# Group 0's FFN behind one attention group instead of two, in a gated cross-attention block on one core

## The chip, the cores and the metric

One NeuronCore of a Trainium2 chip. The time is device microseconds of one execution. Three runs of the kernel before gave 398.0 us in the median (397.19 to 398.45).

## The reference, cut to what matters

x is 4 x 1024 x 256, the context 4 x 64 x 256, 16 heads of 16, eight experts with an inner width of 1024, all float32.

```python
x = x + tanh(g_x) * xattn(layernorm(x), ctx, ctx, mask, Wq, bq, Wk, bk, Wv, bv, Wo, bo)
x = x + tanh(g_f) * ffn(layernorm(x), w1, b1, w2, b2)
# xattn: softmax(where(mask == 0, -1e9, q k^T / 4)) v, then Wo; mask is one row of 64
# ffn: expert e takes tokens e*256.. of the flattened order: gelu(x w1[e]^T + b1[e]) w2[e]^T + b2[e]
```

In the host's layout a group e holds 128 positions of each of the four batches, 512 tokens in four tiles of 128.

## The kernel before, in words

The work is cut in eight groups (E). A group's attention is: statistics of x (VectorE), powers (GpSimd), scaling (ScalarE, `scaled`), transposes (`x_transposed`), a high and a low part of the transposed x (`x_hi` on ScalarE, `x_lo` on VectorE; a product of float32 is made of three float32r passes, `passes`), `queries`, and then for each tile t `scores`, `maxima` and `shift` (VectorE), `exps` (ScalarE), `prob_transposed`, `prob_out` (ScalarE), `weighted_values` and `normalise` (VectorE: a reciprocal and a multiplication). After the four tiles come `o_hi`, `o_lo`, `out_projection` and `residual`. A group's FFN is: statistics again, `scaled(g, 1)`, `f_transposed`, `f_hi`, `f_lo`, eight chunks of `hidden` with `gelu`, `h_hi` (ScalarE) and `h_lo` (VectorE), four tiles of `ffn_out`, each with a `final` addition on VectorE, and a store. GpSimd splits the two weight matrices of each group into high and low parts (`split_w1`, `split_w2`) out of one buffer `w_raw`, which SyncE loads again only when the split before is done; it also adds the biases (`add_bo`, `add_b2`).

Each engine has its list written out by hand, and semaphores with counted values tie the lists together. There is a ramp (attention of group 0 and group 1, the queries of group 2), then rounds: round e has the FFN of group e, the attention of group e+2, the out projection and second normalisation of group e+1 and the queries of group e+3 (`iteration(e, a, g, n, core, more)`, a = e+1, g = e+2, n = e+3). Rounds 0 to 4 are a loop on each engine (`Fori(0, E - 3)`), rounds 5 and 6 are written out with less in them, and the FFN of group 7 ends the program.

PSUM has eight banks, in four pairs: score_ps, trans_ps, hid_ps, attn_ps. Score tiles use two pairs at a time (`score_banks`: score and trans; `side_banks`: score and hid). Hidden chunks rotate over hid_ps and attn_ps, y uses the two hid_ps banks in turn, weighted values the two attn_ps banks in turn.

At the start, small products on TensorE (L416, L417) count the mask; from them VectorE makes `gsel`, with which TensorE gathers the context (L422); the keys come from L439, the context is transposed (L429), and values are made (L452). Group 0's x is loaded as one transfer on ScalarE's queue (L679), all else on SyncE's.

## Time and profile before

| | |
|---|---|
| median of three runs | 398.0 us |
| the profiled execution, own time | 397.29 us |
| its span, first to last instruction | 395.6 us |
| busy: TensorE / VectorE / ScalarE / GpSimd | 90% / 71% / 60% / 53% |
| mean granted TensorE clock | 0.978 |
| read from HBM, written | 23.65 MB, 4.19 MB |

The own time is 1.7 us over the span: what lies ahead of the first and behind the last instruction. A matrix product's busy time overlaps that of its neighbours, so a share near 100% means a full queue and not a peak. The granted clock is a share of 2.4 GHz; 0.50 is the lower of the two levels, 1.2 GHz.

### The profile page before, as it was taken

The numbers are of one execution on the slowest core, as the hardware profiler recorded it, in microseconds if no ns is written. First come the engines' busy times: TensorE is split into PE (matmuls) and PEld (weight loads), VectorE is DVE, ScalarE is ACT, GpSimd is POOL, SyncE is SP. The second block draws the span as 40 slices with busy tenths as digits, with TensorE's granted clock in tenths as the row PEclk, the third lists the DMA queues.
The fourth block names the chain that finished last, engine by engine and source line by source line (L and its number), as shares of the span: only waits on it lengthen the run. The fifth ranks groups of instructions, "written<-read, shape, count | busy, mean of one in ns | idle before, by whom it ended". The sixth has DMA issues, their size and how long they took to land.

```text
span 395.6 us, 9295 instructions
## 1 busy us (share of the span) xinstructions
PE 357.3 (90%) x3420; PEld 305.9 (77%) x3420; DVE 281.4 (71%) x527; ACT 236.3 (60%) x375; POOL 208.9 (53%) x326
## 2 busy tenths in 40 slices
PE   2987946798999999999999999999999999999987
PEld 2766735666898779887988789877988798889876
DVE  3439797778986788678896798688886878754431
ACT  1366515748756685568566775768557764672640
POOL 3477504740762755364852775374555572547750
PEclk9996995999999999999999999999999999999999
DMA  6842100030110132013200222013201302130401
GB/s 197 351 162 57 53 2 0 2 120 1 38 72 2 53 119 106 0 53 119 93 13 0 87 85 106 0 53 119 106 0 53 121 18 94 53 121 2 159 0 55
DMA packets 7749, 28.13 MB, mean 71 GB/s; under 512 B 1648, under 2 KB 3056, under 8 KB 5680
## 3 DMA queue, kind: packets, MB, share of 16 engines
q1 hardware_dynamic: 7584, 27.32, 19.4%
q10 hardware_dynamic: 144, 0.52, 0.4%
q8 instruction: 14, 0.23, 0.2%
q14 instruction: 7, 0.06, 0.0%
HBM read 23.65 MB, written 4.19 MB: 70 GB/s over the span
## 4 chain that ended last, share of the span: by engine, by line
PE 59%; DVE 21%; issue 7%; ACT 4%; POOL 4%; DMA 2%; DVEq 1%; POOLq 0%; SPq 0%; ACTq 0%
PE hid_ps L403 8%; DVE rden L912 7%; PE hid_ps L408 6%; PE hid_ps L411 6%; PE score_ps L403 5%; PE score_ps L411 4%; PE score_ps L408 4%; PE trans_ps L499 4%; PE attn_ps L513 4%; PE score_ps L486 3%; DVE prob L900 3%; PE attn_ps L403 3%; PE attn_ps L411 3%; PE attn_ps L408 3%; DVE smax L893 3%
## 5 line engine op out<-in xcount | busy, mean ns | idle before, releaser
L311 POOL TENSOR_TENSOR w_lo<-w_raw,w_hi 128x512 fp32r<-128x512 f32 x64 | 80.5, 1291 | 0.0
L912 DVE RECIPROCAL rden<-attn_ps 128x256 f32<-128x256 f32 x32 | 56.1, 1753 | 23.3 <-PE attn_ps L513 23.1
L403 PE MATMUL hid_ps<-w_hi,hT_hi 128*128 128x256 f32 x240 | 71.0, 296 | 0.0
L307 POOL TENSOR_SCALAR w_hi<-w_raw 128x512 fp32r<-128x512 f32 x64 | 37.9, 620 | 59.1 <-DMA w_raw<-in_w 27.8
L408 PE MATMUL hid_ps<-w_lo,hT_hi 128*128 128x256 f32 x240 | 67.7, 282 | 0.0
L411 PE MATMUL hid_ps<-w_hi,hT_lo 128*128 128x256 f32 x240 | 67.7, 282 | 0.0
L280 POOL TENSOR_TENSOR rstd<-var_eps,minus_half 128x2 f32<-128x2 f32 x32 | 21.7, 695 | 59.9 <-DVE var_eps L875 59.8
L403 PEld LDWEIGHTS hid_ps<-w_hi,hT_hi 128*128 128x128 f32 x240 | 45.7, 190 | 4.2 <-issue 2.6
L721 ACT ACTIVATE probT<-trans_ps 128x512 f32<-128x512 f32 x64 | 34.8, 595 | 23.3 <-PE trans_ps L499 23.3
L408 PEld LDWEIGHTS hid_ps<-w_lo,hT_hi 128*128 128x128 f32 x240 | 45.9, 191 | 0.2
L411 PEld LDWEIGHTS hid_ps<-w_hi,hT_lo 128*128 128x128 f32 x240 | 45.8, 191 | 0.0
L335 POOL TENSOR_TENSOR xs<-xs,b_g 128x256 f32 (+1 forms) x32 | 22.6, 737 | 39.5 <-ACT norm_f L741 39.2
L714 ACT ACTIVATE prob<-prob 128x1024 f32<-128x1024 f32 x32 | 32.5, 1052 | 17.8 <-DVE prob L900 17.7
L499 PE MATMUL trans_ps<-ident,prob 128*128 128x128 f32 x256 | 36.0, 287 | 4.8 <-ACT probT L721 3.0
L929 DVE TENSOR_TENSOR hT_lo<-hid_ps,hT_hi 128x512 fp32r<-128x512 f32 x32 | 22.1, 690 | 23.6 <-ACT hT_hi L754 23.6
L499 PEld LDWEIGHTS trans_ps<-ident,prob 128*128 128x128 f32 x256 | 30.6, 148 | 6.6 <-ACT prob L714 3.2
L486 PE MATMUL score_ps<-keys,qT 32*128 32x128 f32 x248 | 23.6, 311 | 12.7 <-DVE prob L900 11.9
L486 PEld LDWEIGHTS score_ps<-keys,qT 32*128 32x128 f32 x248 | 17.5, 198 | 22.6 <-DVE prob L900 12.8
L746 ACT ACTIVATE hid_ps<-hid_ps,b_sb 128x512 f32<-128x512 f32 x32 | 21.2, 662 | 20.6 <-PE hid_ps L407 11.9
L929 DVE TENSOR_TENSOR hT_lo<-attn_ps,hT_hi 128x512 fp32r<-128x512 f32 x32 | 21.9, 687 | 10.0 <-ACT hT_hi L754 10.0
L893 DVE TENSOR_REDUCE smax<-score_ps 128x8 f32<-128x512 f32 x31 | 21.3, 686 | 10.3 <-PE trans_ps L486 8.8
L403 PE MATMUL hid_ps<-fT_hi,w_hi 128*128 128x512 f32 x64 | 27.2, 424 | 0.7
(146 smaller groups left out, 934.4 us busy)
## 6 DMA issues: line engine op xcount, KB each, us to landing
w_raw<-in_w SPq DMA_DIRECT2D x16, 1024.0 KB, 4.8
out<-xs SPq DMA_DIRECT2D x7, 512.0 KB, 2.6
xs<-in_x SPq DMA_DIRECT2D x1, 3072.0 KB, 14.7
b_sb<-in_b SPq DMA_DIRECT2D x8, 128.0 KB, 4.7
xs<-in_x ACTq DMA_DIRECT2D x1, 512.0 KB, 3.5
xs<-in_x SPq DMA_DIRECT2D x1, 512.0 KB, 5.2
out<-xs SPq DMA_DIRECT2D x1, 384.0 KB, 2.3
probT<-in_ctx SPq DMA_DIRECT2D x1, 256.0 KB, 4.6
```

Source lines behind the costliest of these rows:

```text
L307: gp.tensor_scalar(hi[:, part], w_raw[:, part], 1.0, 0.0, ALU.mult, ALU.add).then_inc(hi_parts, 1)
L311: last = gp.tensor_tensor(lo[:, part], w_raw[:, part], hi[:, part].bitcast(F32), ALU.subtract)
L403: mm(o, w_hi, m_hi, start=start, stop=False)
L408: mm(o, w_hi, m_lo, start=False, stop=False)
L411: return mm(o, w_lo, m_hi, start=False, stop=stop)
L486: last = mm(banks[jj // 2][:, jj % 2, c * P:(c + 1) * P], qT[rows, c, t * P:(t + 1) * P], keys[rows, t, c, :, :].rearrange("p a k -> p (a ...
L499: last = nc.tensor.transpose(trans_ps[c][:, j * P:(j + 1) * P], prob[:, t, spot * P:(spot + 1) * P], ident[:, :])
L714: activation(prob[:, t, :], prob[:, t, :], ACT.Exp).then_inc(p_ready, 1)
L721: activation(probT[:, t % 2, c * (PAIRS // C):(c + 1) * (PAIRS // C), :], trans_ps[c][:, :].rearrange("p (j q) -> p j q", q=P), ACT.Copy). ...
L893: v.tensor_reduce(smax[:, t, n * PAIRS:(n + 1) * PAIRS].rearrange("p (i h) -> p i h", i=2), banks[n][:, :, 0:D].rearrange("p i (h k) -> p ...
L912: v.reciprocal(rden[:, t % 2, :], attn_ps[t % 2][:, D:2 * D]).then_inc(rden_done, 1)
L929: v.tensor_tensor(hT_lo[:, f, :], h_banks[f % 4], hT_hi[:, f, :].bitcast(F32), ALU.subtract).then_inc(h_ready, 1)
```

## The change

- The program's ramp holds the attention of group 0 alone. Then a stretch written out by hand on each engine has the FFN of group 0 with the attention of groups 1 and 2 in it, the out projection of group 1 and the queries of groups 2 and 3. The loop begins with round 1.
- In that stretch weighted values use attn_ps[0] alone (`banks=1`), and y uses attn_ps[1] alone (`y_ramp_ps`).
- The first chain: x of group 0 is loaded in two halves and its statistics, powers, scaling, transposes and queries go by halves; wq is loaded on ScalarE's queue and its high part made on ScalarE. The mask is one broadcast load, and VectorE counts it (a product with three picking rows and a sum) in place of TensorE. Keys are written from PSUM in one step each, one half by VectorE and one by ScalarE, with 1/4 folded into `parity`. Context transposes and value products come behind the first scores.
- Out projection, residual, second statistics and scaling of group 0 go tile by tile (`first_projection`, `first_residual`, `first_hi`, `first_lo`).
- Six products of ones (`idle_products`) run ahead of the first real product; nothing reads them.
- GpSimd: `split_w2(0)` ahead of `add_bo(2)`; `split_w1(1)`, `power(3, 0)`, `power(1, 1)`, `add_b2(1)` and `add_bo(3)` before the loop.

The diff, cut to the new orders (removed lines of the old orders are left out; they stand in the listing above):

```diff
...
-            sp.dma_start(mrow_i[:, :], mask.to_broadcast([K, K])).then_inc(mask_loaded, 16)
-            for half in range(2):
-                sp.dma_start(mcol_i[half * K:(half + 1) * K, :], mask.rearrange("o k -> k o")).then_inc(mask_loaded, 16)
+            sp.dma_start(mrow_i[:, :], mask.to_broadcast([P, K])).then_inc(mask_loaded, 16)
             sp.dma_start(ctx_sb, ctx).then_inc(ctx_loaded, 16)
             sp.dma_start(w_set[:, 0, :, :], wk).then_inc(wk_loaded, 16)
             sp.dma_start(bk_sb[:, :], bk).then_inc(wk_loaded, 16)
-            sp.dma_start(w_set[:, 1, :, :], wq).then_inc(wq_loaded, 16)
-            sp.dma_start(bq_sb[:, :], bq).then_inc(wq_loaded, 16)
+            sp.dma_start(xs[:, B * D:2 * B * D], x[1, :, :]).then_inc(x1_loaded, 16)
...
+            pool.sem_inc(rstd2_ready, 2)
+            pool.sem_inc(product2_ready, 2)
+            pool.sem_inc(bias2_ready, 2)
+            power_half(0, 0, 0)
+            power_half(0, 0, 1)
+            pool.wait_ge(wq_hi_ready, 1)
+            gp.tensor_tensor(wq_lo[:, :, :], w_set[:, 1, :, :], wq_hi[:, :, :].bitcast(F32), ALU.subtract).then_inc(wq_ready, 1)
+            gp.memset(counted[:, :], 0.0).then_inc(vals_zero, 1)
+            gp.memset(bv_w, 0.0).then_inc(vals_zero, 1)
+            gp.memset(vals[:, :, :, :], 0.0).then_inc(vals_zero, 1)
+            pool.wait_ge(xn_ready, 1 * B)
...
+            pool.wait_ge(xn_ready, 2 * B)
+            power(2, 0)
             add_b2(0)
-            power(2, 0)
+            split_w2(0)
             add_bo(2)
+            pool.wait_ge(h_ps_ready, FC)
+            split_w1(1)
+            pool.wait_ge(xn_ready, 3 * B)
+            power(3, 0)
+            pool.wait_ge(x1n_ready, B)
+            power(1, 1)
+            add_b2(1)
+            add_bo(3)
...
+            def idle_products(count):
+                for _ in range(count):
+                    mm(trans_ps[1][:, 0:D], rden[:, 0, 0:P], rden[:, 1, :], start=True, stop=True)
...
+            def weighted_values(g, t, banks=2, first=False):
                 pe.wait_ge(pT_ready, g * (B * C) + t * C + C)
                 if not first or t >= 2:
-                    pe.wait_ge(o_ready, g * B + t - 1)
-                bank = attn_ps[t % 2]
+                    pe.wait_ge(o_ready, g * B + t + 1 - banks)
+                bank = attn_ps[t % banks]
...
+                if banks is y_ramp_ps and start == 0:
+                    if t == 0:
+                        pe.wait_ge(h_ready, e * FC + FC)
+                    else:
+                        pe.wait_ge(final_done, e * B + B + t)
...
+            pe.sem_inc(wo_ps_ready, 2)
+            pe.wait_ge(junk_ready, 1)
+            idle_products(WARM)
+            context_gathered(0)
+            pe.wait_ge(pool_const, 1)
+            x_half_transposed(0)
+            context_gathered(1)
+            keys_product(0)
+            keys_product(1)
+            x_half_transposed(1)
+            pe.wait_ge(wq_ready, 1)
+            queries_half(0)
+            pe.wait_ge(keys_ready, 2)
+            scores(0, 0, side_banks, 1, 1)
+            queries_half(1)
+            pe.wait_ge(pool_const, 2)
             context_transposed()
+            scores(0, 1, side_banks)
             values_product(0)
+            scores(0, 2, side_banks, 1, 2)
             values_product(1)
+            pe.wait_ge(q_ready, C)
+            prob_transposed(0, 0, False)
             scores(0, 3, side_banks)
+            pe.wait_ge(vals_ready, 1)
+            pe.wait_ge(vals_ones_ready, 1)
+            weighted_values(0, 0, 2, True)
             prob_transposed(0, 1)
             pe.wait_ge(vals_ready, 2)
+            weighted_values(0, 1, 2, True)
             prob_transposed(0, 2)
+            pe.wait_ge(shifted, 4 * C)
+            x_transposed(1)
+            weighted_values(0, 2)
             prob_transposed(0, 3)
             weighted_values(0, 3)
             pe.wait_ge(wo_ready, 1)
             pe.wait_ge(pT_ready, B * C)
...
+            first_projection(0)
+            first_projection(1)
+            queries(1)
+            first_projection(2)
+            first_projection(3)
+            scores(1, 0, side_banks)
+            f_transposed(0, attn_ps)
+            scores(1, 1)
+            hidden(0, 0)
+            scores(1, 2)
+            hidden(0, 1)
+            hidden(0, 2)
+            scores(1, 3)
+            hidden(0, 3)
+            hidden(0, 4)
+            pe.wait_ge(shifted, 2 * B * C)
+            x_transposed(2)
+            hidden(0, 5)
+            hidden(0, 6)
+            hidden(0, 7)
+            prob_transposed(1, 0)
+            queries(2)
             prob_transposed(1, 1)
+            pe.wait_ge(h_ready, FC)
+            weighted_values(1, 0, 1)
+            scores(2, 0, side_banks)
             prob_transposed(1, 2)
+            weighted_values(1, 1, 1)
+            ffn_out(0, 0, 0, 4, y_ramp_ps)
+            scores(2, 1, side_banks)
             prob_transposed(1, 3)
+            weighted_values(1, 2, 1)
+            ffn_out(0, 0, 4, FC, y_ramp_ps)
+            scores(2, 2, side_banks)
+            weighted_values(1, 3, 1)
+            ffn_out(0, 1, 0, 4, y_ramp_ps)
+            prob_transposed(2, 0, False)
+            scores(2, 3, side_banks)
+            prob_transposed(2, 1)
+            weighted_values(2, 0, 1)
+            ffn_out(0, 1, 4, FC, y_ramp_ps)
+            pe.wait_ge(shifted, 3 * B * C)
+            out_projection(1, hid_ps)
+            weighted_values(2, 1, 1)
+            x_transposed(3)
+            prob_transposed(2, 2)
+            ffn_out(0, 2, 0, 4, y_ramp_ps)
+            weighted_values(2, 2, 1)
+            ffn_out(0, 2, 4, FC, y_ramp_ps)
+            prob_transposed(2, 3)
+            queries(3)
+            weighted_values(2, 3, 1)
+            pe.wait_ge(pT_ready, 3 * B * C)
+            f_transposed(1)
+            ffn_out(0, 3, 0, FC, y_ramp_ps)
...
+            act.sem_inc(oT_hi_ready, 2)
+            scaled(0, 0, (0, 1))
+            act.wait_ge(wq_loaded, 32)
+            activation(wq_hi[:, :, :], w_set[:, 1, :, :], ACT.Copy).then_inc(wq_hi_ready, 1)
+            gathered_out(0)
+            x_hi_half(0)
+            gathered_out(1)
+            scaled(0, 0, (2, 3))
+            second_keys()
+            x_hi_half(1)
+            q_out_half(0)
+            q_out_half(1)
...
+            f_hi(0, attn_ps)
             exps(1, 1)
+            nc.scalar.preload_act_table(ACT.Gelu)
+            for f in range(FC):
+                gelu(0, f)
+                h_hi(0, f)
+                if f == 1:
+                    scaled(2, 0)
+                if f == 4:
+                    x_hi(2)
+            nc.scalar.preload_act_table(ACT.Exp)
             prob_out(1, 0)
             exps(1, 2)
+            q_out(2)
             prob_out(1, 1)
             exps(1, 3)
             prob_out(1, 2)
+            exps(2, 0)
             prob_out(1, 3)
             o_hi(1, 0)
+            exps(2, 1)
+            prob_out(2, 0)
+            scaled(3, 0)
...
+            f_lo(0, attn_ps)
+            maxima(1, 1)
+            shift(1, 1)
             dve.wait_ge(x_loaded, 16)
+            dve.wait_ge(product1_ready, 2 * 2)
             stats(2, 0)
+            maxima(1, 2)
+            shift(1, 2)
+            h_lo(0, 0)
+            maxima(1, 3)
+            shift(1, 3)
+            h_lo(0, 1)
+            h_lo(0, 2)
+            h_lo(0, 3)
+            h_lo(0, 4)
+            h_lo(0, 5)
             x_lo(2)
+            h_lo(0, 6)
+            h_lo(0, 7)
+            dve.wait_ge(product1_ready, 3 * 2)
+            stats(3, 0)
+            normalise(1, 0, 1)
+            maxima(2, 0, side_banks)
+            shift(2, 0, side_banks)
+            normalise(1, 1, 1)
+            maxima(2, 1, side_banks)
+            shift(2, 1, side_banks)
+            normalise(1, 2, 1)
             o_lo(1, 0)
+            final(0, 0, y_ramp_ps)
+            maxima(2, 2, side_banks)
+            shift(2, 2, side_banks)
+            normalise(1, 3, 1)
+            maxima(2, 3, side_banks)
+            shift(2, 3, side_banks)
             o_lo(1, 1)
+            normalise(2, 0, 1)
+            final(0, 1, y_ramp_ps)
+            residual(1, hid_ps)
+            stats(1, 1)
+            normalise(2, 1, 1)
+            x_lo(3)
+            normalise(2, 2, 1)
+            final(0, 2, y_ramp_ps)
+            o_lo(2, 0)
+            normalise(2, 3, 1)
+            f_lo(1)
+            o_lo(2, 1)
+            final(0, 3, y_ramp_ps)
...
```

## Rows read from the trace of the kernel before

**Rows 1.** Stages of the span: each engine's busy time, granted clock, DMA share, GB/s.

```profile
core 0: us, PE busy (x) PEld busy (x) DVE busy (x) ACT busy (x) POOL busy (x), PEclk, DMA share, GB/s
0.00:26.76 26.76, 18.52 (x80) 15.18 (x80) 8.82 (x36) 8.50 (x15) 12.79 (x39) 1.00 0.72 262
26.76:84.15 57.39, 40.03 (x521) 32.33 (x520) 46.62 (x78) 31.39 (x52) 32.42 (x49) 0.85 0.06 20
84.15:128.91 44.76, 42.22 (x424) 36.15 (x420) 35.53 (x65) 30.43 (x48) 17.38 (x29) 1.00 0.15 51
128.91:172.35 43.44, 42.23 (x421) 36.15 (x421) 34.50 (x65) 29.30 (x47) 24.73 (x37) 1.00 0.17 63
...
128.91:395.60 266.69, 256.56 (x2400) 222.25 (x2400) 190.39 (x349) 165.98 (x261) 146.28 (x210) 1.00 0.19 66
```

**Rows 2.** The chain that ended last, in the ramp: start, us, what, how many.

```profile
2.04 3.91 DMA mcol_i<-in_mask
...
8.13 3.66 PE score_ps L422 x16
...
14.90 3.41 PE hid_ps L439 x8
...
39.54 1.01 PE attn_ps L513 x32
40.55 1.02 PE trans_ps L499 x8
...
54.67 0.12 PE trans_ps L411
```

**Rows 3.** DMA issues up to 40 us: KB each, median us to landing.

```profile
xs<-in_x ACTq DMA_DIRECT2D x1, 512.0 KB, 3.5
...
probT<-in_ctx SPq DMA_DIRECT2D x1, 256.0 KB, 4.6
```

**Rows 4.** Groups by shape up to 130 us: busy us, mean ns, idle before.

```profile
L912 DVE RECIPROCAL rden<-attn_ps 128x256 f32<-128x256 f32 x12 | 21.0, 1752 | 8.6 <-PE attn_ps L513 8.6
...
L311 POOL TENSOR_TENSOR w_lo<-w_raw,w_hi 128x512 fp32r<-128x512 f32 x12 | 15.0, 1288 | 0.0
L721 ACT ACTIVATE probT<-trans_ps 128x512 f32<-128x512 f32 x24 | 13.2, 594 | 6.6 <-PE trans_ps L499 6.6
...
L714 ACT ACTIVATE prob<-prob 128x1024 f32<-128x1024 f32 x12 | 12.4, 1053 | 6.7 <-DVE prob L900 6.6
...
L280 POOL TENSOR_TENSOR rstd<-var_eps,minus_half 128x2 f32<-128x2 f32 x12 | 8.1, 697 | 28.5 <-DVE var_eps L875 28.5
L893 DVE TENSOR_REDUCE smax<-score_ps 128x8 f32<-128x512 f32 x11 | 7.5, 686 | 7.9 <-PE trans_ps L486 6.4 <-PE hid_ps L486 1.4
L900 DVE TENSOR_TENSOR prob<-score_ps,smax 128x512 f32<-128x512 f32 x11 | 7.5, 681 | 0.0
...
L741 ACT ACTIVATE norm_x<-xs,bias_ln,rstd 128x256 f32<-128x256 f32 x12 | 6.2, 589 | 2.2 <-POOL bias_ln L290 2.1
...
L914 DVE TENSOR_TENSOR attn<-attn_ps,rden 128x256 f32<-128x256 f32 x12 | 5.1, 425 | 0.4
...
L746 ACT ACTIVATE hid_ps<-hid_ps,b_sb 128x512 f32<-128x512 f32 x4 | 2.6, 660 | 1.5 <-PE hid_ps L411 1.5
...
L796 ACT ACT_TABLE_LOAD x2 | 2.6, 1283 | 0.0
...
L754 ACT ACTIVATE hT_hi<-hid_ps 128x512 fp32r<-128x512 f32 x4 | 2.4, 598 | 0.1
...
L924 DVE SCALAR_TENSOR_TENSOR xs<-trans_ps,gate,xs 128x512 f32<-128x512 f32 x2 | 1.5, 746 | 0.6 <-PE trans_ps L411 0.6
```

**Rows 5.** TensorE and its granted clock between 58 and 68 us.

```profile
58.00:60.00 2.00, 0.00 (x0) 0.88 0.00 0
...
62.00:64.00 2.00, 2.00 (x20) 0.50 0.00 0
```

**Rows 6.** The out projection's first weight load, in order of time.

```profile
49.65 0.19 PEld L403 LDWEIGHTS trans_ps<-wo_hi,oT_hi 128*128 128x128 f32 x1 [0.61 <-issue]
```

More of the change, by code:

```diff
@@ L49 @@
 EPS = 1e-5
+WARM = 6
 JJ = PAIRS // C
@@ new lines, in _ @@
+            first_spread(1)
+            dve.wait_ge(pool_const, 7)
+            dve.wait_ge(wk_loaded, 32)
+            v.tensor_scalar(bk_gated[:, :], parity[:, :], bk_sb[:, 1:2], None, ALU.mult).then_inc(bk_ready, 1)
+            first_variance(1)
+            x_lo_half(0)
+            dve.wait_ge(x1_loaded, 16)
+            dve.wait_ge(product1_ready, 1 * 2)
+            stats(1, 0)
+            dve.wait_ge(kv_ps_ready, 1)
+            for side in range(2):
+                last = v.tensor_scalar(keys[:, :, 0, side, :], hid_ps[0][:, 0:B * K].rearrange("p (b k) -> p b k", b=B),
+                                       bk_sb[:, 0:1], parity[:, side:side + 1], ALU.add, ALU.mult)
@@ L953, in _ @@
+            last.then_inc(keys_ready, 1)
+            x_lo_half(1)
+            maxima(0, 0, side_banks)
+            shift(0, 0, side_banks)
             dve.wait_ge(vals_zero, 2)
@@ L975, in _ @@
[L975 to L986 removed]
+            maxima(0, 1, side_banks)
+            shift(0, 1, side_banks)
             dve.wait_ge(gate_ready, 1)
```

412 lines of the change are left out of this document (233 added, 179 removed).

## The prediction

> **What bounds the kernel now.** I read first the busy table by stages, then the chain that ended last, then the groups by shape, then the clock. The stages tell most: from 128.91 us to the end TensorE is busy 256.56 of 266.69 us, and one full round of the loop (128.91 to 172.35) holds 42.23 us of matrix work in 43.44 us [rows 1]. The loop is full. The ramp is not: up to 26.76 us TensorE works 18.52 us, and from there to 84.15 us, where the first hidden product of group 0 starts, 40.03 of 57.39 us, with VectorE at 46.62 us [rows 1]. Two groups of attention run there in each other's waits, with no FFN products between them. The chain in the ramp starts with a mask DMA (3.91 us), then 16 context products (3.66 us), 8 key products (3.41 us) and more [rows 2]. So the time is the moment when round 1 of the loop starts (128.91 us) plus 266.69 us behind it [rows 1].
>
> **What the change does to that sum.** Round 1 and all behind it have the same instructions in the same order: attention of groups 1 and 2 done, queries of 3 done, FFN of 0 done. I keep the 266.69 us. What moves is the start of round 1, and I build it again in four stages with the durations of the rows, putting 0.1 us on each hand-over.
>
> **Stage A, to the first scores of group 0 (26.76 us before).** x of group 0 comes in halves on ScalarE's queue; the whole took 3.5 us to land [rows 3], so I take 3.9 us on the clock for the first half. The mask is one broadcast instead of three loads, and the counting goes from TensorE to VectorE. Two statistics of 0.41 each with their short followers: to 5.25. GpSimd's power 0.70 [rows 4] and two small operations: to 6.5. Two scaled tiles of 0.59, paced 0.5: to 7.65. The gather matrix: six short VectorE operations behind the mask, to 6.7. None of them stands in the trace at 128x192; each costs less than the 0.69 of a 512-wide reduction [rows 4], and its width, 0.375 of that, gives 0.26. I take 0.25 for each of the six; at 0.69 each they would cost 2.6 us more, at nothing 1.5 less, of which the wait for x's tiles hides 1. Context c=0, which had landed 4.6 us after its issue [rows 3] and is issued 1.2 us sooner, is gathered 6.8 to 7.7 if a product takes half of 0.228 (3.66/16 [rows 2]). Then ScalarE: wq_hi 8.3, context out 8.7, xT_hi half 9.3, context out 9.7, two tiles 10.7. Keys products at 0.43 each (3.41/8 [rows 2]): 9.8 to 11.6; second transposes 12.1; queries of a half, 12 products at 0.12 [rows 2]: 13.6; queries out 14.5. wq_lo on GpSimd is done at 10.5, and VectorE, with the statistics of group 1 put in (2.1 us), has its keys at 12.9; both are hidden, and without that cover each would cost its own length. First scores: **14.6**, 12.2 us sooner. The value products (16) and context transposes no longer stand ahead of them; they come back in stage B.
>
> The six idle products are not in the trace. Such a 256-column float32 product is 0.43 us [rows 2], at half clock twice that, so all six take 2.6 to 5.1 us from 1.1 us on; they end by 6.3, ahead of the gather at 6.8: cost nothing, between 0 and, if the gather came sooner, 1 us. Gain: the context products and what follows at full pace, 0 to 1.8 us (half of 3.66 [rows 2]); I took the gain above. The granted clock shows 1.00 in the first stage [rows 1], yet the same kind of product takes 0.228 us for 64 columns there and 0.43 us for 256 columns later [rows 2], which fits half speed at first. The Trainium skill ("TensorE: Matmul & The Clock Gate", section "What's actually happening") says that the slow clock is the default and activity lifts it. By that rule the idle products pay as I count; by the clock column alone they would pay nothing and the sum would be up to 1.8 us longer.
>
> **Stage B, first scores to first out projection (22.9 us before, 26.76 [rows 1] to 49.65 [rows 6]).** Here each score tile waits for the shift of the one before (a pair of maxima 1.2 and a pair of shifts 1.2: two of 0.68 that overlap by 0.1 [rows 4]), with context transposes, value products (2 x 1.8) and the second queries between: score tiles at 14.6, 18.9, 22.2 and 25.9, last shift 29.1. GpSimd ends both value biases at 27.1. Then transposes 1.02 and weighted values 1.01 on TensorE [rows 2] alternate with probT copies (1.07 a pair), exponentials 1.06 and group 1's scaling on ScalarE [rows 4]: weighted values at 27.0, 30.1, 33.3 and 36.0, out projection from **37.0**: 22.4 us. The work is the same as before in another order, so I expect no gain here. Both ends: 20 (the four weighted values at the pace of before) and 26 (each score tile one hand-over and one foreign ScalarE operation later).
>
> **Stage C, out projection to the first hidden product.** It goes by tiles: reciprocal 1.75 and multiplication 0.42 [rows 4] for the last tile end at 40.2; four residuals with their statistics at 1.1 each, interleaved with the low parts, end at 45.5; power chain 46.7; last tile scaled 47.3; transposed 48.0; scores (1,0) take VectorE from 45.6 to 48.0 and one exponential stands ahead of fT_hi on ScalarE (49.15); hidden product from **49.9**, its low parts at 51.0. w1's split (4 x 0.62 + 4 x 1.29 = 7.4 us, [rows 4]) ends at 34.5, off the chain. So 35.3 us from first scores to hidden, where before the same two points lie 57.4 us apart, since a whole second attention stood between.
>
> **Stage D, hidden product (0,0) to hidden product (1,0): 44.76 us before [rows 1].** It now also holds most of group 1's attention: three score tiles, eight transpose and weighted-value blocks of 1.0, transposes and queries of group 2 (12 products of 512 columns at 0.23, twice the 0.12 of 256 [rows 2]): 13.4 us of TensorE, so 42.2 + 13.4 = 55.6 us is its floor. First half, bounded by ScalarE: shift (1,1) 53.5, exponential 54.6, Gelu table 1.28, then eight Gelu-and-copy pairs at 1.35, one scaling of 2.07 and one xT_hi of 1.09 [rows 4] (69.8), last low part 70.4. Second half, bounded by VectorE and one attention bank: weighted values of groups 1 and 2 have attn_ps[0] alone, y has attn_ps[1] alone, so each tile waits for the normalisation of the one before, with scores and shifts of group 2 in between. VectorE's list to the third normalisation of group 2: 7 x 2.15 + 4 shift pairs x 2.4 + three low parts 2.1 + three y additions 1.5 + residual 1.5 + two statistics 4.2 + x_lo 1.2 + waits of 2.4 = 37.6 us: 108.0. TensorE at its end: weighted values (2,2), half of y 2, transposes, queries 3, weighted values, transposes, y 3 = 1.0+1.45+1.0+2.75+1.0+1.0+2.85 from 103.6: 114.9 with hand-overs. GpSimd: w2's split by 68.4, needed at 77.2 (8.8 us of cover); w1(1) can be loaded only then, split to about 81.4, and the power for group 3 behind it, to 83.4, needed at 89.4. Its add_bo(3) moves into the front of round 1, ahead of w2(1)'s split: 2.8 us against a cover of some 7.
>
> To 114.9 I add 1.0 for matrix work at half clock: before, TensorE idled from 58 to 60 and was granted 0.50 at 62 to 64, while it worked without a pause [rows 5]; in stage C it is thinly used from 41 to 50. I add 1.1 for what the hand-overs leave out. Bounds of the two together: 0 and 6. Round 1 starts at **117.0**, 11.9 us sooner.
>
> **The sum.** Span 395.6 - 11.9 = 383.7; the execution's own time, 1.7 us over its span, 397.29 - 11.9 = 385.4. The median of the runs, 398.0, stands 0.7 above that, so 386.0. By terms: A -12.2, B -0.5, C and D together +0.8 against the 79.26 us from 49.65 to 128.91 (80.0 us from 37.0 to 117.0). The gain is thus booked in stage A; the earlier FFN gives TensorE other work, but VectorE's and ScalarE's sum stays.
>
> **Rivals.**
> 1. *The ramp runs at half clock and late* (weaker gain). For: the clock at 0.50 behind an idle stretch [rows 5]; the new ramp has more small gaps. Against: most TensorE work there is not last. If 8 blocks of about 1 us on the chain between 15 and 56 us double, -11.9 becomes -4: 394. The Trainium skill (the page named above, section "HAM oscillation — how this bites in real kernels") says that idle gaps between bursts bring the slow clock back each time; rows 5 agree. Chance 0.22, for 389 to 396.8.
> 2. *The stages pack better.* The floor of stage D is 55.6 against my 67.1; if half of the difference goes, 380.3. Chance 0.16, below 382.
> 3. *Slower: one bank each for attention and y.* Place: the eight weighted-value blocks of groups 1 and 2. If nothing fills between, a tile costs normalisation 2.15, shift pair 2.4, its own products 1.0 and hand-overs 0.4 = 6.0; eight are 48 us from 70.4, and behind them VectorE's 9.5 us of residual, statistics, y and low parts with 3.9 us of f transposes and y 3: 131.8, time 400.9. It decides from 1.5 us of extra wait per tile on (11.9/8). Against: VectorE's list is interleaved so that the shift pair covers the products. Chance 0.06, above 399.2.
> 4. *Nothing moves* (0.3% is 1.2 us, what a measurement of this kernel can tell from no change): stage A's gain ends in a later DMA, such as w2(0) or w1(1), whose split paces the rest. Against: the covers of 8.8 and 6 us. Chance 0.04: 396.8 to 399.2.
>
> My forecast, 382 to 389: 0.52. Faster 0.52+0.22+0.16 = 0.90, same 0.04, slower 0.06. The range 379 to 394 leaves out some 0.05 below and 0.13 above.
>
> **What would show it.** Right: scores (0,0) at 14 to 16 us; first hidden product at 49 to 53; hidden (1,0) at 115 to 119; from there 266.7 us; VectorE over 85% busy between 70 and 108. Wrong: context products still at 0.228 us; hidden (0,0) after 56; weighted values of group 1 waiting over 1.5 us per tile; a round 1 longer than 43.4 us by GpSimd's late split.

## The result, and the profile after

The changed kernel takes 388.21 us in the median of four runs (387.75 to 388.29), the kernel before beside it 397.84: a ratio of 0.9743, 95% interval 0.972 to 0.9766. Run again later it gave 388.13 (386.57 to 390.61) against 398.6, ratio 0.9731 (0.9689 to 0.9774). The profiled execution took 388.23 us, 1.7 over its span of 386.5.

The first view cuts the changed kernel's span at the prediction's four stages (columns as in [rows 1]).

```profile
core 0: us, PE busy (x) PEld busy (x) DVE busy (x) ACT busy (x) POOL busy (x), PEclk, DMA share, GB/s
0.00:19.50 19.50, 14.58 (x56) 11.94 (x56) 8.43 (x33) 7.59 (x14) 11.26 (x36) 0.82 0.85 290
19.50:42.00 22.50, 19.27 (x277) 16.09 (x277) 18.94 (x28) 15.45 (x29) 12.35 (x16) 1.00 0.20 73
42.00:55.80 13.80, 10.75 (x81) 7.68 (x77) 11.81 (x28) 6.29 (x12) 6.43 (x15) 0.92 0.15 61
55.80:119.65 63.85, 58.70 (x633) 49.48 (x634) 54.78 (x99) 42.19 (x69) 33.12 (x52) 0.94 0.10 36
119.65:386.50 266.85, 256.21 (x2402) 222.30 (x2400) 189.45 (x348) 166.31 (x261) 146.56 (x210) 1.00 0.19 67
```

The reader is to see three things. The last row is that of before (266.69 us in [rows 1]): the loop is untouched. The long stretch from 55.8 us is 63.85 us with 58.70 of matrix work, where the ramp of before had 40.03 us of it in 57.39 [rows 1]. And the first stage, 26.76 us before, is 19.5 and not the 14.6 of the forecast. The chain that ended last tells why (start, us, what):

```profile
1.24 7.54 DMA probT<-in_ctx
8.78 0.04 issue
8.82 1.67 PE score_ps L458 x8
10.49 1.04 PE attn_ps L492 x4
11.53 1.90 PE score_ps L458 x8
13.43 3.21 PE hid_ps L474 x8
16.64 0.44 PE attn_ps L492 x4
...
18.55 0.85 ACT qT L818 x2
19.40 0.14 issue
19.53 0.38 PE score_ps L536 x2
```

The mask's load, which stood first in [rows 2], is gone from the chain; ctx stands there, issued 1.4 us sooner than before and landing 7.5 us behind its issue, where it took 4.6 [rows 3]. It wasn't late alone. VectorE's part of the mask stands behind the statistics of x's first half in its list, and that half, too, came late (start, us, what):

```profile
5.86 0.75 DVE L1123 BATCH_NORM_STATS2 stat<-xs 128x6 f32<-128x256 f32 x2 [4.30 <-DMA xs<-in_x]
...
6.81 0.16 DVE L1161 TENSOR_SCALAR mrow<-mrow_i 128x64 f32<-128x64 int32 x1
...
8.06 0.28 DVE L1174 SCALAR_TENSOR_TENSOR gsel<-attn,first 64x64 f32<-64x64 f32 x1
```

`gsel`, without which the context can't be gathered, was ready at 8.34, only 0.44 us ahead of ctx.

The key products (3.21 us of chain) cost what they cost before (3.41 in [rows 2]), and the clock of these stretches is the lower level, 0.50:

```profile
core 0: us, PE busy (x), PEclk, DMA share, GB/s
8.00:10.00 2.00, 1.18 (x7) 0.79 1.06 354
10.00:12.00 2.00, 2.00 (x10) 0.50 1.12 383
12.00:14.00 2.00, 2.00 (x9) 0.50 0.98 373
14.00:16.00 2.00, 2.00 (x6) 0.50 1.01 410
```

The six idle products ran from 1.61 to 6.50 us; then TensorE stood still for 2.3 us until ctx had landed, began the context products at the higher level and fell to the lower one between 9.0 and 9.5 us. In the last big stage the waits on the attention banks are small (waiting engine and line, releaser: us, times, longest):

```profile
DVE rden L1077 <- PE attn_ps L563: 4.4, 3, 2.5
PE attn_ps L563 <- DVE attn L1079: 4.1, 5, 1.5
```

### The profile page after: what moved, and what is told of

The parts are those of the page before. It is cut to its first block, busy times and chain, and to the rows that moved or that the text cites. A ratio compares the mean times of both kernels' runs of the same rounds, so it can differ in the third digit from the quotient of the medians.

```text
span 386.5 us, 9199 instructions
## 1 busy us (share of the span) xinstructions
PE 359.5 (93%) x3440; PEld 307.5 (80%) x3440; DVE 283.4 (73%) x533; ACT 237.8 (62%) x382; POOL 209.7 (54%) x327
## 4 chain that ended last, share of the span: by engine, by line
PE 57%; DVE 22%; issue 7%; ACT 5%; POOL 4%; DMA 3%; DVEq 0%; POOLq 0%; SPq 0%; ACTq 0%
DVE rden L1077 8%; PE hid_ps L439 8%; PE hid_ps L444 6%; PE hid_ps L447 6%; PE attn_ps L439 4%; PE attn_ps L447 4%; PE score_ps L439 4%; PE attn_ps L444 4%; PE attn_ps L563 4%; PE score_ps L447 3%; PE score_ps L444 3%; PE score_ps L536 3%; DVE smax L1058 3%; PE trans_ps L549 3%; DVE prob L1065 3%
## 5 line engine op out<-in xcount | busy, mean ns | idle before, releaser
L439 PE MATMUL hid_ps<-w_hi,hT_hi 128*128 128x256 f32 x208 | 61.5, 296 | 0.0
L444 PE MATMUL hid_ps<-w_lo,hT_hi 128*128 128x256 f32 x208 | 58.8, 282 | 0.0
L447 PE MATMUL hid_ps<-w_hi,hT_lo 128*128 128x256 f32 x208 | 58.7, 282 | 0.0
L280 POOL TENSOR_TENSOR rstd<-var_eps,minus_half 128x2 f32<-128x2 f32 x28 | 19.0, 697 | 54.7 <-DVE var_eps L1039 54.2
L439 PEld LDWEIGHTS hid_ps<-w_hi,hT_hi 128*128 128x128 f32 x208 | 39.7, 191 | 3.5 <-issue 2.2
L348 POOL TENSOR_TENSOR xs<-xs,b_g 128x256 f32<-128x256 f32 (+1 forms) x32 | 22.6, 738 | 32.6 <-ACT norm_f L878 32.2
L444 PEld LDWEIGHTS hid_ps<-w_lo,hT_hi 128*128 128x128 f32 x208 | 39.8, 191 | 0.2
L447 PEld LDWEIGHTS hid_ps<-w_hi,hT_lo 128*128 128x128 f32 x208 | 39.7, 191 | 0.0
L549 PE MATMUL trans_ps<-ident,prob 128*128 128x128 f32 x256 | 33.5, 274 | 0.0
L563 PE MATMUL attn_ps<-probT,vals 128*32 128x128 f32 x512 | 26.7, 278 | 6.7 <-DVE attn L1079 4.1
L883 ACT ACTIVATE hid_ps<-hid_ps,b_sb 128x512 f32<-128x512 f32 x32 | 21.2, 662 | 19.0 <-PE hid_ps L443 11.5
```

What stands on the lines that cost most here:

```text
L439: mm(o, w_hi, m_hi, start=start, stop=False)
L444: mm(o, w_hi, m_lo, start=False, stop=False)
L447: return mm(o, w_lo, m_hi, start=False, stop=stop)
L549: last = nc.tensor.transpose(trans_ps[c][:, j * P:(j + 1) * P], prob[:, t, spot * P:(spot + 1) * P], ident[:, :])
L563: last = mm(bank[j * PW:(j + 1) * PW, at + c * P:at + (c + 1) * P], lhs, probT[:, t % 2, place(pair), :], start=True, stop=True)
```

## The experiments

Three moments tell the kernels apart: the first context product, the first scores of group 0, and the first hidden product of round 1. All numbers are of the profiled executions but the last column. A profiled execution isn't always near the median: those of e3, e7 and e11 were the slowest of their kernels' runs, those of e1, e2, e5, e9 and e12 the fastest. e10 and e11 ran on another chip than e1 to e9, e12 and e13 on a third; the kernel before took 397.8 to 398.8 us in the median beside every group of runs. e8, with y alternating between the two halves of its bank, gave no result: TensorE would have written into the bank while VectorE still read it, with nothing to order the two. What y's single bank costs has no run of its own.

| kernel | first context product | from there to the first scores | scores | scores to round 1 | profiled us | median us |
|---|---|---|---|---|---|---|
| before | 8.13 | 18.63 | 26.76 | 102.15 | 397.29 | 397.84 |
| changed | 8.82 | 10.71 | 19.53 | 100.12 | 388.23 | 388.21 |
| changed, run again (e11) | 9.77 | 12.21 | 21.98 | 100.52 | 390.61 | 388.13 |
| e1, no idle products | 8.78 | 11.35 | 20.13 | 99.78 | 388.54 | 390.16 |
| e2, twelve idle products | 8.95 | 7.63 | 16.58 | 100.09 | 385.07 | 385.99 |
| e3, x in one load | 11.14 | 12.32 | 23.46 | 100.58 | 393.89 | 391.35 |
| e4, first chain alone | 8.65 | 10.71 | 19.36 | 106.80 | 394.97 | 395.32 |
| e5, order of the loads back | 9.13 | 10.72 | 19.85 | 100.15 | 388.56 | 390.64 |
| e6, ctx ahead of the mask | 10.05 | 11.75 | 21.80 | 100.33 | 390.76 | 390.96 |
| e7, out projection by halves | 8.95 | 12.32 | 21.27 | 100.72 | 391.45 | 391.1 |
| e9, mask in one row | 9.65 | 7.79 | 17.44 | 100.09 | 385.64 | 386.07 |
| e10, the same, spread earlier | 8.31 | 9.22 | 17.53 | 100.09 | 385.52 | 384.63 |
| e12, one idle product more | 7.94 | 7.65 | 15.59 | 100.04 | 383.88 | 384.10 |
| e13, loads reordered once more | 10.68 | 7.63 | 18.31 | 99.93 | 386.77 | 387.0 |

**e1 and e2: the idle products.** `WARM = 6` becomes 0 in the one and 12 in the other.

> The changed kernel without its six idle products. Theory (they buy nothing, since the clock is back at its lower level when the first real work runs, 10 to 16 us): 388.2, between 387.5 and 389; the context products keep about 0.21 us each. Rival (they pay as the prediction counted, up to 1.8 us): 389.5 to 390.5, context products later at full pace.

> Twelve idle products instead of six, so that they reach to the first context product at 8.8 us. Theory (half clock in the first chain is worth part of the missing 5 us): the context, key and transposed products from 8.8 to 16.6 us at full pace, context products 0.11 us each instead of 0.21, first scores at about 17 instead of 19.5, time 386. Rival (the loads set the chain and the clock is hidden): unchanged, 388.2, or up to 0.5 slower since the gather waits for the last idle product.

Without them: 390.16 us (388.54 to 391.82), ratio 0.981 (0.9775 to 0.9844). With twelve: 385.99 (385.07 to 386.15), 0.9692 (0.9676 to 0.9709). TensorE in the first 14 us with twelve (start, us, engine, line, what):

```profile
1.62 7.40 PE L452 MATMUL trans_ps<-rden 128*128 128x256 f32 x24 [1.62 <-DVE rden L1016]
8.95 1.10 PE L458 MATMUL score_ps<-gsel,probT 64*128 64x64 f32 x8
9.98 0.66 PE L492 MATMUL attn_ps<-ident,norm_x 128*128 128x128 f32 x4
10.56 1.10 PE L458 MATMUL score_ps<-gsel,probT 64*128 64x64 f32 x8
11.60 2.11 PE L474 MATMUL hid_ps<-norm_f,prob 128*128 128x256 f32 x8
```

and without any:

```profile
8.78 1.94 PE L458 MATMUL score_ps<-gsel,probT 64*128 64x64 f32 x8 [8.78 <-DMA probT<-in_ctx]
10.65 1.11 PE L492 MATMUL attn_ps<-ident,norm_x 128*128 128x128 f32 x4
11.70 1.97 PE L458 MATMUL score_ps<-gsel,probT 64*128 64x64 f32 x8
13.59 3.65 PE L474 MATMUL hid_ps<-norm_f,prob 128*128 128x256 f32 x8
```

The same instructions take 1.10, 1.10 and 2.11 us against 1.94, 1.97 and 3.65. With no gap ahead of the context products, the way from them to the scores is 7.63 us instead of 10.7 to 12.3. The whole of it reaches the end of the kernel: 100.1 us from scores to round 1 in e2 as in the changed kernel. The six of the change don't shorten that way reliably: in its own two profiled executions it was 10.71 and 12.21, and without any 11.35. What six bring over none is not settled: 388.2 and 390.2 as medians (the rival's range), but the ranges (386.57 to 390.61, and 388.54 to 391.82) overlap, and the profiled executions took 388.23 and 390.61 with six and 388.54 without.

**e3: x of group 0 in one load again.**

```diff
-            for half in range(2):
-                part = slice(half * 2 * D, (half + 1) * 2 * D)
-                act.dma_start(xs[:, part], x[0, :, part]).then_inc((x0_loaded, x0_more_loaded)[half], 16)
+            act.dma_start(xs[:, 0:B * D], x[0, :, :]).then_inc(x0_loaded, 16)
```

> Group 0's x in one load of 4 KB rows instead of two of 2 KB, the rest as in the changed kernel. Theory A (the halves cost extra transfer time that the context's load then lacks): x lands at about 5 instead of 5.9 us, the context at 8.0 to 8.5 instead of 8.8, time 387.5. Theory B (the context's load is late because of wq, which now runs beside it in another queue): x whole lands later than the first half did, context unchanged at 8.8, time 388.2 to 388.8.

391.35 us (390.9 to 393.89), ratio 0.9825 (0.9808 to 0.9843). Dearer than either theory had it: x landed 7.3 us behind its issue and ctx 9.9, the first context product came at 11.14 (in the slowest of its five runs). Halves are right, and both figures for x of the forecast (3.5 and 3.9 us) belong to other company on the wires.

**e4: the first chain alone, with the ramp of before behind it.** The loads, the counting of the mask, the halves of x and the idle products stay; the attention of group 1 again stands ahead of group 0's FFN, out projection by halves, loop from round 0.

```diff
-            scores(1, 1)
-            hidden(0, 0)
-            scores(1, 2)
-            hidden(0, 1)
...
+            with pe.Fori(0, E - 3) as i:
```

> The new first chain alone: everything up to the last weighted values of group 0 as in the changed kernel, behind it the ramp of the kernel before (two attention groups, out projection and second statistics of group 0 by halves, loop from round 0). My booking (the gain is the first chain's, 7 us of it at the first scores; the early FFN gives some 1.6 us): about 390.5, between 389 and 392, and the first hidden product at 76 to 77 instead of 84.15. Rival (the gain is the early FFN's, and the first chain's lead is lost again in the old ramp behind shifts of group 1): 394 to 397.

395.32 us (394.92 to 396.51), ratio 0.9935 (0.9912 to 0.9958): the rival's range, and 4.8 us above the author's own booking. The scores come 7.40 us sooner than before; the out projection starts 3.85 us sooner (45.80 against 49.65 [rows 6]) and round 1 2.75 us sooner (126.16 against 128.91 [rows 1]). Between scores and round 1, in this kernel and then in the changed one:

```profile
19.36:126.16 106.80, 88.22 (x985) 74.20 (x985) 84.28 (x147) 64.32 (x106) 50.31 (x78) 0.94 0.12 44
```

```profile
19.53:119.65 100.12, 88.72 (x985) 73.22 (x986) 85.53 (x153) 63.93 (x108) 51.90 (x81) 0.95 0.13 48
```

The same 985 matrix instructions and the same busy time within 0.5 us; the stretch is 6.7 us shorter, because TensorE stands still for 11.4 us of it instead of 18.6. And in the kernel before, with its first chain, these points lie 102.15 us apart with 82.25 us of matrix work (40.03 and 42.22 in [rows 1]): the new first chain moves 6 us of products (context transposes, values, the second half of the queries) behind the first scores. So of its 7.4 us 4.65 are given back in the old ramp: 3.55 up to the out projection, where TensorE is busy for 22.78 of 26.44 us against 18.50 of 22.89 before, and 1.1 from there to the first hidden product. The other half of the question, the new order behind the old first chain, was not run.

**e5 and e6: what ctx waits for.** e5 puts Wq behind Wk on SyncE's queue and x of group 1 behind Wv; e6 issues ctx ahead of the mask.

```diff
 (e5)
-            act.dma_start(w_set[:, 1, :, :], wq).then_inc(wq_loaded, 16)
+            sp.dma_start(w_set[:, 1, :, :], wq).then_inc(wq_loaded, 16)
...
 (e6)
-            sp.dma_start(mrow_i[:, :], mask.to_broadcast([P, K])).then_inc(mask_loaded, 16)
             sp.dma_start(ctx_sb, ctx).then_inc(ctx_loaded, 16)
+            sp.dma_start(mrow_i[:, :], mask.to_broadcast([P, K])).then_inc(mask_loaded, 16)
```

> The changed kernel with the order of the loads taken back: Wq and bq go behind Wk and bk on SyncE's queue, and x of group 1 behind Wv, so that ScalarE's queue carries x of group 0 alone. In the changed kernel ctx landed 7.5 us after its issue (8.8 us on the clock), Wk 7.4, Wq 7.2. Theory 1 (the landings are late because Wq and x of group 1 share the wires with ctx and Wk): ctx lands at 7 to 7.6 us, 1.2 to 1.8 us sooner, the first scores come at 17.7 to 18.5 instead of 19.53, the time is 386.5 to 387.5. Theory 2 (ctx is late by itself, whatever is queued beside it, since little moves before 3 us): ctx lands at 8.5 to 9, and Wq, landing 2 us later than now, becomes last at the query products: scores at 20 to 21.5, 389 to 390.5.

> The changed kernel with ctx issued ahead of the mask on SyncE's queue (issue at 0.80 instead of 1.24 us, the mask's 0.44 us behind it). If ctx's landing counts from its issue (7.5 us), it lands at 8.3 instead of 8.8; the mask, landed 4.0 us after its issue, comes at 5.4 to 6 and its seven small VectorE steps (some 1.9 us) still end ahead of 8.3: scores 0.4 us sooner, 387.6 to 388. If the small mask load is what holds the first packets back (256 bytes to each of 128 partitions), ctx comes over 1 us sooner: 386.5 to 387.3. Rival: the mask is now last at the context products, because small packets wait behind ctx's: scores later than 19.53, 388.5 to 389.5.

e5: 390.64 us (388.56 to 391.84), ratio 0.9817 (0.9782 to 0.9852). ctx landed 7.8 us behind its issue: the moved Wq and x of group 1 aren't what holds it. The Trainium skill ("DMA: Bandwidth & Descriptors", section "Issuing engines are not separate DMA queues") says that all issuing engines share the same DMA engines, so another queue brings no bandwidth; e5 agrees, ctx taking 7.5 us with Wq on one queue and 7.8 on the other.

e6: 390.96 us (388.31 to 391.41), ratio 0.9799 (0.9749 to 0.9848). ctx landed 4.4 us behind its issue, at 5.2, and the first half of x 3.9 instead of 5.5, but the mask only 6.9 behind its own, so that gsel came at 9.9: both the gain and the rival's delay came, and the delay was the larger. TensorE stood idle from 6.3 to 10.05, and its granted clock fell to 0.50 within that time, at about 8.8 us. The load rates show where the mask sits (GB/s in 40 slices of 0.35 us from the start). In e5, with the mask first, and in e6, with ctx first:

```profile
GB/s 0 0 0 0 0 10 15 58 131 173 195 209 309 323 421 258 199 205 188 176 176 187 182 212 311 355 369 401 404 404 375 401 370 412 309 442 360 340 369 354
```

```profile
GB/s 0 0 0 0 0 146 322 263 281 380 228 228 187 196 94 50 116 146 307 318 311 241 220 287 358 416 398 389 401 389 369 310 161 179 63 219 296 390 377 451
```

10 to 58 GB/s against 146 to 322 from 1.75 to 2.8 us. With the 32 KB of mask in front, 256 bytes to each of 128 partitions, everything behind and beside them starts 1 us later. Why this load does so is open: the kernel before also began with a mask load over partitions, 16 KB into 64 of them, and moved 222 GB/s from 1.75 to 2.1 us, where the changed kernel moved 11.

**e7: out projection, residual and second normalisation of group 0 by halves**, the early FFN kept.

```diff
-            first_projection(0)
-            first_projection(1)
+            out_projection(0, trans_ps, (1,))
             queries(1)
-            first_projection(2)
-            first_projection(3)
+            out_projection(0, trans_ps, (2,))
...
```

> The changed kernel, but the output projection of group 0, its residual, statistics and normalisation go by halves of two tiles, as all later groups do and the kernel before did, instead of tile by tile; the early FFN and the first chain stay. Theory 1 (of the 7.1 us that the new ramp brings beyond the first chain, most is the earlier FFN): hidden (0,0) comes some 1 to 3 us later than 55.79 (wider steps: 0.69 us for a half against two of 0.39, the statistics of four tiles behind the last residual), round 1 at 120 to 122, 389 to 391. Theory 2 (most of it is the tile-wise chain): hidden (0,0) at 60 or later, 392.5 to 395.

391.1 us (390.6 to 391.45), ratio 0.9815 (0.9783 to 0.9847). That median can't be read against 388.2, since its first chain ran at the lower level (12.32 us); from the scores on it is 100.72 against 100.12. e11 and e3, with the tiles and the same slow first chain, have 100.52 and 100.58, so the tiles bring 0.1 to 0.6 us at round 1, and the rest of the 6.7 us is the order of the FFN and what goes with it. The first hidden product comes 1.4 us later behind the scores than with the tiles (37.69 against 36.26 us), as Theory 1 had it; most of that is gone again by round 1.

**e9, e10, e12: the mask in one row.** It is loaded as 256 bytes into one partition, and TensorE spreads it with a product against a row of ones. VectorE now reads it ahead of the statistics of x instead of behind them. e9 spreads it behind the third idle product with five more to follow; e10 behind the first with four to follow; e12 with five.

```diff
-            sp.dma_start(mrow_i[:, :], mask.to_broadcast([P, K])).then_inc(mask_loaded, 16)
+            sp.dma_start(mrow_i[0:1, :], mask).then_inc(mask_loaded, 16)
...
-            idle_products(WARM)
+            idle_products(1)
+            pe.wait_ge(sems_mask[0], 1)
+            mm(trans_ps[0][:, 0:K], rden[0:1, 0, 0:P], mrow[0:1, :], start=True, stop=True).then_inc(mask_spread, 1)
+            idle_products(WARM)
...
```

(The lines are those of e10 and e12, with `WARM` 4 and 5; e9 has `idle_products(3)` ahead and 5 behind.)

> The changed kernel, but the mask is loaded as one row of 256 bytes into one partition instead of into 128 partitions, and TensorE spreads it with a product against a row of ones between the third idle product and five further ones (eight idle products in all). With ctx issued ahead of the mask the loads moved 146 to 322 GB/s at 1.8 to 2.5 us and ctx landed 4.4 us after its issue; with the mask ahead of it they moved 10 to 60 GB/s at that time and ctx took 7.5 to 7.8. Theory 1 (the mask's load into 128 partitions holds everything queued with it): x and ctx now land as in that run, ctx at 5.5 to 6.5 us, gsel is ready at 6.5 to 7, the context products start at 6.5 to 7.5 and run at 1.1 to 1.3 us for eight; the first scores come at 14 to 15.5; and as round 1 came 100.1 to 100.3 us behind the first scores in four kernels of this form, and the end 266.8 us behind round 1, the span is 381 to 382.5 and the time 382.5 to 384.5. Theory 2 (the loads are slow at the start whenever ctx is issued second, whatever its forerunner's size): ctx lands at 8.5 us again, scores at 16.5 to 17.5, time 385.5 to 387.

> As the run with the mask in one row, but its spreading product comes behind the first idle product and four follow it (five in all instead of eight). There ctx had landed at about 7.1 us and gsel was ready at 6.5, yet the context products began at 9.65, since TensorE still ran idle products from 5.09 to 9.72. Theory 1 (those idle products held the chain, and the clock rises by the real work just as well): idle products end at about 7, the context products begin at 7.1 to 7.3, the first scores come at 15 to 16, round 1 100.1 to 100.7 us behind them, time 383 to 385. [...]

> The mask in one row and its spreading product behind the first idle product, with five idle products behind that instead of four (six in all). With four, the idle products ended at 7.16, TensorE stood idle for 1.16 us until ctx had landed at 8.3, the context products ran at the higher level (1.10 us for eight) but the key products at the lower (3.67 against 2.11). Theory 1 (the idle 1.16 us is what let the clock down over the key products): the fifth product fills it, the key products take 2.1 us, the first scores come at 15.9 to 16.5, the span is 382 to 383 and the median 383.3 to 384.3, with a spread under 2 us. Theory 2 (where the clock rises is left to chance with so few products): median 384 to 387, spread of 3 us or more as with six in the changed kernel (386.6 to 390.6).

e9: 386.07 us (385.64 to 389.73), ratio 0.9723 (0.9667 to 0.9779). The loads moved 270 GB/s from 2 to 2.5 us instead of 16; the first half of x landed 3.4 us behind its issue (5.5 in the change), ctx 5.9, and gsel was ready at 6.5, as Theory 1 had it. But the idle products, at half pace, ran to 9.7 us and held the context products, so that the time fell into Theory 2's range for another reason. e10: 384.63 (383.49 to 386.94), 0.9659 (0.9602 to 0.9716): they ended at 7.2, ctx took 7.1 us this time, and behind the gap of 1.16 us the key products fell to the lower level (3.67 us); the scores came at 17.53 and not at 15 to 16. e12: 384.10 (383.88 to 387.41), 0.9677 (0.9626 to 0.9728), the best version with e10:

```profile
3.38 4.63 PE L455 MATMUL trans_ps<-rden 128*128 128x256 f32 x10
7.94 1.10 PE L461 MATMUL score_ps<-gsel,probT 64*128 64x64 f32 x8
8.97 0.66 PE L495 MATMUL attn_ps<-ident,norm_x 128*128 128x128 f32 x4
9.56 1.10 PE L461 MATMUL score_ps<-gsel,probT 64*128 64x64 f32 x8
10.59 2.11 PE L477 MATMUL hid_ps<-norm_f,prob 128*128 128x256 f32 x8
12.54 0.60 PE L495 MATMUL attn_ps<-ident,norm_x 128*128 128x128 f32 x4
```

No gap, the higher level throughout, scores at 15.59, 3.9 us sooner than in the change, and the time 4.1 us lower by the medians. Three of the four runs lie within 0.3 us and one 3.4 above, a spread as Theory 2 had it. That this one ran its first chain at the lower level is likely by its size, and its mean granted clock was 0.987 against 0.991 in the other three, but it was not profiled.

e12 and the changed kernel both run six idle products ahead of the gather. In the changed kernel they end 2.3 us ahead of it, and the way to the scores takes 10.71 us; in e12 they end on it, and it takes 7.65. e13 has six as well, ending on the gather, and takes 7.63. So the gap decides here, and not their number.

The Trainium skill ("DMA: Bandwidth & Descriptors", section "Rules for kernel authors") says that the tile's shape sets how many descriptors a load becomes, one partition few and 128 partitions 128 small ones, and leaves open which is faster for the same bytes. This case doesn't settle that, since the row carries 256 bytes and the broadcast 32 KB. What the runs show is the load behind it: ctx took 5.9 to 7.1 us behind the row and 7.4 to 8.5 behind the broadcast (9.9 with x in one load).

**e11: the changed kernel once more, beside e10.**

> The changed kernel itself, unaltered, beside the kernel before on this chip. The runs with six idle products and small edits elsewhere spread over 3 us (388.6 to 391.8) where those with twelve spread over 1.1. If six leave it open where the clock rises, this one too comes at 388 to 391, with the first scores anywhere from 19.5 to 21.5 us by its first chain's pace, and 100.1 us from there to round 1; if the edits made the others slow, it gives 387.8 to 388.3 again.

388.13 us (386.57 to 390.61): the first of its two cases as to the spread. The way from context products to scores was 12.21 us here and 10.71 in the first profile, and ctx landed 8.5 us behind its issue instead of 7.5. The small differences of e5, e6 and e7 in their medians are of this size and not read.

**e13: the loads once more.** e12's kernel with ctx ahead of the one-row mask, and x of group 1 behind Wv and bv.

```diff
-            sp.dma_start(mrow_i[0:1, :], mask).then_inc(mask_loaded, 16)
             sp.dma_start(ctx_sb, ctx).then_inc(ctx_loaded, 16)
+            sp.dma_start(mrow_i[0:1, :], mask).then_inc(mask_loaded, 16)
...
```

> As that kernel, and ctx is issued ahead of the one-row mask, and x of group 1 (512 KB) behind Wv and bv instead of ahead of them. Theory 1 (ctx and Wk share the wires with what is issued next to them): ctx lands 1 us or more sooner than 8.3 (0.44 of it by the earlier issue), Wk and bk sooner too, the first scores come at 14.5 to 15.5, 382 to 383.5. Theory 2 (the chain is then held by x's normalisation, or the clock): scores at 16 to 17.5, 383.5 to 385.5. x of group 1 lands at about 12.5 instead of 9.5 and its statistics began at 12.8, so this costs nothing to 0.5 us.

387.0 us (386.1 to 387.29), ratio 0.9719 (0.9687 to 0.975). A miss of both theories: ctx took 4.3 us, but the single row behind it was there only at 5.39, where it had been read at 2.04 ahead of ctx, and TensorE's spreading product stood in front of the idle products:

```profile
5.39 0.18 DVE L1165 TENSOR_SCALAR mrow<-mrow_i 1x64 f32<-1x64 int32 x1 [3.83 <-DMA mrow_i<-in_mask]
...
5.62 0.69 PE L635 MATMUL trans_ps<-mrow,rden 1*128 1x64 f32 x2 [2.79 <-DVE mrow L1165]
```

## Why the prediction was right, and where it wasn't

The time of 386.0 was 2.2 us too low, and inside the range. Its frame held: the end comes 266.85 us behind round 1 (266.69 in [rows 1]), and between 266.2 and 267.0 in all other profiled executions but those of e7 (267.7) and e3 (268.2). The start of round 1 was given as 117.0 and is 119.65. By stages, forecast and measured: A 14.6 and 19.53; B 22.4 and 22.46; C 12.9 and 13.80; D with its additions 67.1 and 63.86. The errors, +4.9, +0.1, +0.9, -3.2 and +0.2 for the rest, are the 2.8 us of span. That the sum lies so near is in part luck: the 4.9 us missed in A and the 3.2 us too many in D have nothing to do with each other. The prediction's own signs say as much. Scores at 14 to 16, the first hidden product at 49 to 53 and hidden (1,0) at 115 to 119 all failed (19.53, 55.79, 119.65), and a sign of being wrong appeared, context products still at about 0.228 us (1.67 and 1.97 us for eight). The last 266.7 us, VectorE's share (87% from 70 to 108 us), the waits under 1.5 us per tile and a round 1 of 43.1 us held.

- **Stage A, the gather at 6.8.** The step that failed first is "context c=0, which had landed 4.6 us after its issue and is issued 1.2 us sooner". It began at 8.82. The landing was carried over from an order of loads where ctx was issued at 2.67 us to one where it is issued at 1.24, straight behind a load into 128 partitions. e6 (4.4 us with ctx first) and e9 and e12 (5.9 and 6.0 behind one row) show it; e5 clears the moved Wq and x of group 1. That is 2.0 of the 4.9 us. A second step failed beside it: the half of x, taken at 3.9 us on the clock, was there at 5.9, and because VectorE takes its statistics ahead of the mask, gsel was ready at 8.34 and not at 6.7. The six short operations took 1.5 us as counted; what was wrong is when they could begin. With ctx in time alone the gather would have begun at about 8.4 (an estimate from those rows), so only 0.4 of the 2.0 us is ctx's alone. e6, where gsel came last, shows the same.
- **Stage A, the pace.** From the gather to the scores the forecast had 7.8 us. At the higher level it is 7.63 to 7.79 (e2, e9, e12, e13), so the list of operations was right; in the changed kernel it is 10.71. One price in it was misread: 0.43 us in [rows 2] is one of the two passes in which such a float32 product stands in the trace (the six idle products are twelve), at the lower level, and not a whole product at full pace. At the higher level two passes come to about the same (eight in 2.11 us in e2), so the two misreadings cancel, which is luck. The idle products "cost nothing" and ended at 6.5 as forecast (6.3); what was missed is that with ctx late they leave a gap, and the level falls again. That is the other 2.9 us. The Trainium skill ("TensorE: Matmul & The Clock Gate", section "What's actually happening") says that the slow clock is the default and activity lifts it. The runs agree: 1.94 us for eight context products with no idle ones ahead, 1.10 with twelve.
- **Stage B** held to 0.1 us. It held tile by tile too: weighted values 12.4, 15.5, 18.7 and 21.4 us behind the scores by forecast, 12.6, 15.6, 18.6 and 21.5 measured. But it isn't the same work. The values' and the context's products come on top, and the queries of group 1, which stand ahead of the out projection in the old ramp (2.9 us of e4's chain), now stand behind its first tiles. In e4, with both ahead of it, the out projection comes 3.55 us later behind the scores than before.
- **Stage C** is 0.9 longer, and VectorE's list is where. The last tile's reciprocal began 2.1 us behind the out projection (44.13 against 41.99) and was forecast 1.0 behind it. Ahead of it stood a low part that took 0.92 us (0.39 for the later ones), and the low part of group 1's transposed x, which stage C doesn't name; the low part before, 1.60 us, had already pushed the list back (below):

```profile
42.93 1.27 DVE L1049 TENSOR_TENSOR xT_lo<-score_ps,xT_hi 128x512 fp32r<-128x512 f32 x2
44.13 1.74 DVE L1077 RECIPROCAL rden<-attn_ps 128x256 f32<-128x256 f32 x1
```

- **Stage D** is 3.2 shorter than forecast. Its bounds of 0 to 6 us for clock and hand-overs held no loss: 65.0 without the additions was already 1.1 too much. VectorE was busy 54.78 of 63.85 us; what of the forecast's list overlapped was not taken apart, so why D is shorter stays open.
- **The booking.** "The gain is thus booked in stage A; the earlier FFN gives TensorE other work" is the step that is wrong in kind. Of the 9.26 us by which round 1 starts sooner, e4 gives the first chain alone 2.75 and the new order behind it the other 6.5. The stages' sum could be right without that: it only adds up the new kernel's own stretches, and a lead in stage A shows in it in full although the old ramp would have lost 4.65 us of it.

Of the rivals, the first (ramp at half clock) is part of the truth, 2.9 us of it in stage A and not the eight blocks it named; the granted clock was also 0.92 in stage C and 0.94 in D, which was not priced. The second (packing) came true in part: stage D lies 3.2 us under the forecast, of the 11.5 down to its floor. The third, one bank each, did not come: its point was 1.5 us of wait per tile, and TensorE waited 4.1 us in five waits, 1.5 at most. The fourth named a later weight load, and none stands in the chain of the ramp; the load that came late was the first, ctx, and it cost part of stage A's gain and not the whole.

## What to carry to other kernels

A fixed stretch behind a moment (here 99.8 to 100.7 us from first scores to round 1, then some 266.8) makes every start-up experiment readable: compare that moment, and not only medians that spread by more than the effect. A lead won at the front is worth only what the order behind it lets through, so test the front alone before booking the gain there. Idle products paid here where they ran without a gap up to the first real one, and no longer. A small load spread over 128 partitions at the head of the queue was better made one row and spread by an engine that idles, as long as it stayed ahead of the large loads (e13).

## What the runs showed of the hardware

- The granted clock column reads 1.00 from 2 to 5 us with twelve idle products, but the six idle products of the changed kernel are twelve passes in 4.89 us (0.41 each) and those twelve are twenty-four in 7.40, so the second half took 2.5 us (0.21 each). Before the clock's first change in a trace the durations tell the level, the column doesn't.
- A load of 256 bytes behind one of 256 KB on a queue was read at 5.39 us, and ahead of it at 2.04 (e13, e9).
- The low parts of group 0's four tiles in the changed kernel, the same VectorE subtraction (start, us):

```profile
38.44 1.60 DVE L1140 TENSOR_TENSOR oT_lo<-attn,oT_hi 128x256 fp32r<-128x256 f32 x1
42.09 0.92 DVE L1140 TENSOR_TENSOR oT_lo<-attn,oT_hi 128x256 fp32r<-128x256 f32 x1
...
47.31 0.39 DVE L1140 TENSOR_TENSOR oT_lo<-attn,oT_hi 128x256 fp32r<-128x256 f32 x1
```

  The first two ran while GpSimd was at its split (34.77 to 39.76) and at its additions to x (39.71 to 42.72), the third with GpSimd idle. In e4 a low part of twice the width took 1.49 us beside GpSimd's additions, where 0.69 is usual. These subtractions read both operands from SBUF. The reciprocals beside the same GpSimd work, which read PSUM, took their usual 1.74 to 1.76 us. No run took GpSimd's work away, so this is seen side by side and not shown as the cause.
